# Attention A of a hybrid layer: projections two steps ahead of the copies that empty them, key copies one step later, output bias tile by tile

## The chip, the core and the metric

The kernel runs on one core of a Trainium2 chip. A core has four engines that compute here: TensorE (PE, matrix products into PSUM), VectorE (DVE), ScalarE (ACT) and GpSimd (POOL); SyncE (SP) issues transfers. Each engine works through its own instructions in order, and they wait for each other on semaphores. The metric is the device time of one launch in microseconds (us), median over runs.

## The reference, cut to what matters

The layer is x + attention A, + a mixture of experts, + attention B, + a mixture of experts, each on the normalised x. The change touches attention A alone, on 2 sequences of 1024 tokens, 512 channels:

```python
x = conv_general_dilated(inputs, conv_w, padding='SAME') + conv_b      # 3 taps, to q, k, v of width W = 128
q, k, v = (part.reshape(N * nb, 128, 128) for part in jnp.split(x, 3, axis=-1))   # 16 blocks of 128 tokens
qh = einsum('btd,dhe->bthe', q, wq) + bq      # 16 heads of 64
kh = einsum('btd,dhe->bthe', k, wk) + bk
vh = einsum('btd,dhe->bthe', v, wv) + bv
p  = softmax(where(causal, einsum('bqhe,bkhe->bhqk', qh / 8, kh), NEG_INF))
o  = einsum('bhqk,bkhe->bqhe', p, vh)
return (einsum('bqhe,hed->bqd', o, wo) + bo) @ proj_w + proj_b      # added to x
```

## The kernel before, in words

The program runs its stages one after the other: convolution, attention A, experts, attention B, experts. Attention A holds x in SBUF (`x_sb`, 16 tiles of 128 tokens), and q, k and v of the convolution (`qkvT`).

**Steps.** The stage is a loop over 64 steps (`ALL_STEPS`). A step handles 4 of the 16 heads of one block of 128 tokens, so a block takes 4 steps, and two blocks make a duo of 8 steps; there are 8 duos. Each engine has this loop written out in its own order, and semaphores tie them together. In an even step PE makes the scores of two steps at once (`score_pair`, L605) and the values for 8 heads (`values`, products L71 to L73 with `a_wv_hi`). DVE adds the mask (L498), takes the maximum (L500), the reciprocal of the sums of the step before (L507) and the scaled maximum (`a_shift`, L510). ACT takes the exponential (L441), POOL multiplies with the reciprocal (L569, the scaling), PE transposes the result three steps later (L641), ACT copies the transposes (`a_probT`, L430), and in odd steps PE multiplies them with the values (L653) and DVE copies that (`a_o`, L521). Once a block PE applies `wo` (L664; in the odd step of every second pair of steps) and, two steps later, `proj_w` (L670), and DVE adds the result to x (L529).

**Projections.** Queries and keys of a duo come from 8 products (`project(g, p)`: p even for queries, p odd for keys; six matmuls each, a split into high and low parts, L71 to L73 with `a_split_hi`). ACT copies a query product to `a_qh` with its bias (`q_out`, L402, two operations), DVE a key product to `a_kh` (`k_out`, L475, two operations). Behind the first duo all projections share PSUM bank 3 (`pair_ps`), so that each product waits for the copies of the one before: a key product for `qh`, a query product for `kh`. During duo g the loop makes the projections of duo g + 1: one at the end of each step of PE. In the odd step ACT copies the queries of the even step, ahead of its exponentials, and DVE copies the keys of the same odd step as nearly its last work of the step:

```python
if u < ALL_STEPS and g + 1 < DUOS and u % 2 == 1:
    k_out(g + 1, u % DUO_STEPS)
```

At the start of a duo the scores wait for all its copies. Ahead of the loop stand the splits of the weights into high and low parts (L83 on ACT, L88 on DVE), the 8 projections of duo 0 over four banks, and their copies.

**Output bias.** POOL adds `proj_b` to x ahead of the results of L670: four tiles in one operation (128x2048, L563) at the start and then every 16 steps. Between its scalings it also sums weights for a later stage (L551, L557).

Of the kernel before, what the change touches and what calls it, by code (L numbers as in the profile page):

```python
# [11 lines left out]
ALU = mybir.AluOpType  # L12
AX_X = mybir.AxisListType.X

P = 128
SEQS, LEN, DM = 2, 1024, 512
# [4 lines left out]
GT = GROUP // P  # L21
# [8 lines left out]
BLOCK_STEPS = HA // HPS  # L30
# [4 lines left out]
DUO_STEPS = 2 * BLOCK_STEPS  # L35
DUOS = TILES // 2
ALL_STEPS = TILES * BLOCK_STEPS
# [272 lines left out]
def attention_a_stage(nc, psum, sem, x_sb, ident, qkvT, pre, entry, dram):  # L310
    with ExitStack() as ctx:
# [27 lines left out]
        s = {n: sem("a_" + n) for n in names.split()}  # L339
# [25 lines left out]
        PV = TURN + 1  # L365
        WO, Y = PV + 2, PV + 4
        FIRST_BANKS = (3, 0, 1, 2)

        def duo(u):
            return u // DUO_STEPS  # L370
# [12 lines left out]
        @block.scalar  # L383
        def _(act):
            act.wait_ge(pre["in"], pre["total"])

            def split(g):
                if g >= 2:
                    act.wait_ge(s["projected"], DUO_STEPS * (g - 1))
                take_hi(act, s_hi[:, g % 2, :, :], qkvT[:, 0:2, DUO * g:DUO * (g + 1)]).then_inc(s["hi"], 1)  # L390

            def split_values(g):
                if g >= 2:
                    act.wait_ge(s["v_done"], DUO_STEPS // 2 * (g - 1))
                take_hi(act, sv_hi[:, g % 2, :], qkvT[:, 2, DUO * g:DUO * (g + 1)]).then_inc(s["vhi"], 1)

            def q_out(g, p):

                act.wait_ge(s["projected"], DUO_STEPS * g + p + 1)
                for a in range(2):  # L400
                    t = p // 2 * 2 + a
                    act.activation(qh[:, g % 2, t, :], pair_ps(g, p)[:, a, :], ACT.Identity,  # L402
                                   bias=pre["bq"][:, t:t + 1]).then_inc(s["qh"], 1)

            for w in range(2):
                take_hi(act, wqk_hi[:, w, :], pre["wqk"][:, w, :]).then_inc(s["w_hi"], 1)
            split(0)
            split_values(0)
            take_hi(act, wv_hi[:, :], pre["wva"][:, :]).then_inc(s["w_hi"], 1)
            split(1)  # L410
            act.wait_ge(s["bias_made"], 1)
            act.activation(obias[:, :], out_ps[:, 0:1], ACT.Identity, bias=pre["bo"][:, 0:1]).then_inc(s["bias_ready"], 1)
            for p in range(0, DUO_STEPS, 2):
                q_out(0, p)

            for u in range(ALL_STEPS + Y):
                g = duo(u)
                if u < ALL_STEPS and u % 2 == 0:

                    k = u // 2  # L420
                    act.wait_ge(s["v_done"], k + 1)
                    if k >= HALVES:
                        act.wait_ge(s["pv_done"], k - HALVES + 1)
                    act.activation(v[:, k % HALVES, :], v_ps, ACT.Copy).then_inc(s["v_ready"], 1)
                if TURN <= u < ALL_STEPS + TURN:
                    t = u - TURN
                    act.wait_ge(s["probs_turned"], t + 1)
                    if t >= 4:
                        act.wait_ge(s["pv_done"], (t - 4) // 2 + 1)
                    act.activation(probT[:, t % 4, :], turn_ps[t % 2], ACT.Copy).then_inc(s["probT_ready"], 1)  # L430
                if u < ALL_STEPS and g + 1 < DUOS and u % 2 == 1:
                    q_out(g + 1, u % DUO_STEPS - 1)
                if u < ALL_STEPS:

                    act.wait_ge(s["shift"], u + 1)
                    if u >= 2:

                        act.wait_ge(s["rsum_ready"], u - 1)
                    for m in range(HPS):
                        e = prob[:, u % 4, m, :]  # L440
                        act.activation(e, e, ACT.Exp, bias=shift[:, u % 2, m:m + 1], scale=SCALE_A,  # L441
                                       accum_out=sums[:, u % 2, m:m + 1]).then_inc(s["exp_done"], 1)
                if u < ALL_STEPS and g + 2 < DUOS and u % DUO_STEPS == 1:
                    split(g + 2)
                if u < ALL_STEPS and g + 1 < DUOS and u % DUO_STEPS == 3:
                    split_values(g + 1)
                if is_block_end(u - WO):
                    b = (u - WO) // BLOCK_STEPS
                    act.wait_ge(s["wo_done"], b + 1)
                    if b >= 2:  # L450
                        act.wait_ge(s["y_done"], b - 1)
                    act.activation(oT[:, b % 2, :], out_ps[:, 0:P], ACT.Identity,
                                   bias=obias[:, 0:1]).then_inc(s["oT_ready"], 1)
                if u == ALL_STEPS:
                    entry.root(act, 0, 0, AHEAD_GROUPS[0])

        @block.vector
        def _(dve):
# [11 lines left out]
            def k_out(g, p):  # L470

                dve.wait_ge(s["projected"], DUO_STEPS * g + p + 1)
                for a in range(2):
                    t = p // 2 * 2 + a
                    dve.tensor_scalar(kh[:, g % 2, t, :], pair_ps(g, p)[:, a, :], pre["bk"][:, t:t + 1], None,  # L475
                                      ALU.add).then_inc(s["kh"], 1)
# [13 lines left out]
            for u in range(ALL_STEPS + Y + 1):  # L490
                g = duo(u)
# [16 lines left out]
                if u < ALL_STEPS:  # L508
                    dve.wait_ge(s["max_ready"], u + 1)
                    dve.tensor_scalar(shift[:, u % 2, :], mx[:, u % 2, :], -SCALE_A, None, ALU.mult).then_inc(s["shift"], 1)  # L510
                if u < ALL_STEPS and g + 2 < DUOS and u % DUO_STEPS == 2:
                    split(g + 2)
                if u < ALL_STEPS and g + 1 < DUOS and u % DUO_STEPS == 4:
# [2 lines left out]
                if 0 < t < ALL_STEPS and t % 2:  # L516
                    k, b = t // 2, t // BLOCK_STEPS
# [5 lines left out]
                if is_block_end(u - Y - 1):  # L523
                    b = (u - Y - 1) // BLOCK_STEPS
                    dve.wait_ge(s["y_done"], b + 1)
                    if b % GT == 0:
                        dve.wait_ge(s["pb_added"], b // GT + 1)
                    xt = x_sb[:, b:b + 1, :]
                    dve.tensor_tensor(xt, xt, out_ps.unsqueeze(1), ALU.add).then_inc(s["y_added"], 1)  # L529
                if u < ALL_STEPS and g + 1 < DUOS and u % 2 == 1:  # L530
                    k_out(g + 1, u % DUO_STEPS)
                ahead = u - (ALL_STEPS - STEPS)
                if 0 <= ahead < GT * AHEAD_GROUPS[0]:
                    dve.wait_ge(s["y_added"], ahead + 1)
# [9 lines left out]
        @block.gpsimd  # L544
        def _(pool):
            def head_sum(g, k, part, i):

                if part < 2:
                    if part == 0:
                        pool.wait_ge(entry.sums["wp_in"], 16 * g + 16)  # L550
                    pool.tensor_tensor(wp[:, 2 * part, :], wp[:, 2 * part, :], wp[:, 2 * part + 1, :],  # L551
                                       ALU.add).then_inc(entry.sums["wsum1"], 1)
                else:
                    pool.wait_ge(entry.sums["wsum1"], 2 * g + 2)
                    if i:
                        pool.wait_ge(entry.sums["out"][k], 16 * i)
                    pool.tensor_tensor(wp[:, QPG + k, :], wp[:, 0, :], wp[:, 2, :], ALU.add).then_inc(entry.sums["wsum"], 1)  # L557

            pool.wait_ge(pre["in"], pre["total"])
            for i in range(GROUPS):  # L560

                xg = x_sb[:, GT * i:GT * (i + 1), :]
                pool.tensor_tensor(xg, xg, pre["proj_b"][:, :].unsqueeze(1).broadcast_to([P, GT, DM]), ALU.add).then_inc(s["pb_added"], 1)  # L563
                for u in range(STEPS):
                    if u % 2 == 0 and 2 <= u < 14:
                        head_sum(2 * i + (u - 2) // 6, (u - 2) // 6, (u // 2 - 1) % 3, i)
                    pool.wait_ge(s["rsum_ready"], STEPS * i + u + 1)
                    p = prob[:, u % 4, :, :]
                    pool.tensor_tensor(p, p, rsum[:, u % 2, :].unsqueeze(2).broadcast_to([P, HPS, P]), ALU.mult).then_inc(s["normed"], 1)  # L569

        @block.tensor
        def _(pe):
# [48 lines left out]

            for p in range(DUO_STEPS):
                project(0, p)

            for u in range(ALL_STEPS + Y + 1):
                g = duo(u)
# [29 lines left out]
                if is_block_end(u - WO):  # L656
                    b = (u - WO) // BLOCK_STEPS
# [9 lines left out]
                if is_block_end(u - Y):  # L667
                    b = (u - Y) // BLOCK_STEPS
                    pe.wait_ge(s["oT_ready"], b + 1)
                    pe.matmul(out_ps, oT[:, b % 2, :], pre["proj_w"][:, :], start=True, stop=True).then_inc(s["y_done"], 1)  # L670
                if u < ALL_STEPS and g + 1 < DUOS:
                    project(g + 1, u % DUO_STEPS)

# [1280 lines left out]
```

## Time and profile before

| | |
|---|---|
| median of 3 runs | 1326.49 us (1326.28 to 1328.42) |
| the profiled execution | 1334.33 us, span 1332.5 us |
| mean granted clock of PE in it | 0.932 |
| busy share: PE, PE weight load, DVE, ACT, POOL | 86%, 70%, 59%, 34%, 29% |
| attention A | from about 124 us to 392 us |
| POOL scalings L569 | 64, mean 1111 ns |
| ACT exponentials L441 | 256, mean 398 ns |

The numbers come from one execution. A row of a timeline is one instruction or several alike that follow each other: start, duration (from the first start to the last end), engine, line, output<-input, count, and in brackets the idle time of the engine before it with what ended it. A row of windows lists for a stretch its length and each engine's busy time in it. The ends of matmuls are modelled. Line numbers are those of the kernel before.

### The profile page before, as it was taken

The page shows a single profiled execution, that of the slowest core. Times are in us where ns is not written, and L with a number is a line of the kernel's source. Part 1 is how long each engine was busy: PE and PEld are TensorE (multiplying, and loading weights), DVE is VectorE, ACT ScalarE, POOL GpSimd, SP SyncE. Part 2 cuts the span into 40 slices and gives each one's busy share as a digit, 9 for nine tenths or more (in the row PEclk, how much of TensorE's full clock was granted, in tenths as well). Part 3 has the DMA queues.
Part 4 walks back from the last instruction along what each step waited for, and adds up shares of the span by engine and source line. Part 5 has one row for each costly group of instructions (what it writes and reads, how often), then busy time and mean ns, then how long its engine had stood idle before and what let it go on. Part 6 is the DMA issues. An engine that isn't in the chain of part 4 may idle for free. (4 is left out here: it accounts for less than half of the span.)

```text
span 1332.5 us, 20090 instructions
## 1 busy us (share of the span) xinstructions
PE 1146.5 (86%) x6762; PEld 937.4 (70%) x6762; DVE 790.1 (59%) x1472; ACT 454.3 (34%) x1211; POOL 390.0 (29%) x338
## 2 busy tenths in 40 slices
PE   6998799999878799769999999999999998379910
PEld 5886677778754589648778888888888885279900
DVE  6301567687867344468586566666566677645444
ACT  3201677777752444234331112111121102154400
POOL 3001245354420545054012213222132100155256
PEclk9998799999998889979999999999999998679965
DMA  7000020211118566464021112111121003467567
GB/s 288 0 0 32 0 80 2 80 41 41 41 65 300 186 223 209 155 177 113 25 87 48 48 32 64 44 38 61 31 63 33 23 1 129 174 212 237 179 206 243
DMA packets 57385, 133.73 MB, mean 100 GB/s; under 512 B 9799, under 2 KB 10055, under 8 KB 56144
## 3 DMA queue, kind: packets, MB, share of 16 engines
q1 hardware_dynamic: 44656, 98.98, 21.8%
q0 software_dynamic: 12640, 33.58, 8.9%
q8 instruction: 54, 0.88, 0.3%
q14 instruction: 35, 0.29, 0.1%
HBM read 101.06 MB, written 39.32 MB: 105 GB/s over the span
## 5 line engine op out<-in xcount | busy, mean ns | idle before, releaser
L1742 DVE SCALAR_TENSOR_TENSOR x_sb<-psum,h_small,x_sb 128x512 f32<-128x512 f32 x256 | 191.6, 748 | 15.7 <-DVE x_sb L1742 0.7
L956 POOL DMA_INDIRECT f_xg<-xn,f_idx x94 | 99.4, 1057 | 174.1 <-DVE f_idx L1117 92.5
L569 POOL TENSOR_TENSOR a_prob<-a_prob,a_rsum 128x512 f32<-128x512 f32 x64 | 71.1, 1111 | 139.1 <-DVE a_rsum L507 139.1
L1292 PE MATMUL psum<-f_gu,f_xT 128*128 x752 | 109.6, 293 | 0.5
L1292 PEld LDWEIGHTS psum<-f_gu,f_xT 128*128 128x128 f32 x752 | 100.3, 207 | 4.8 <-issue 3.3
L71 PE MATMUL psum<-h_q_hi,b_xT_hi 128*128 128x512 f32 x256 | 101.5, 396 | 1.6 <-DVE h_q_lo L88 1.6
L441 ACT ACTIVATE a_prob<-a_prob,a_shift 128x128 f32<-128x128 f32 x256 | 99.4, 398 | 9.5 <-DVE a_shift L510 9.3
L73 PE MATMUL psum<-h_q_hi,b_xT_lo 128*128 128x512 f32 x256 | 100.0, 391 | 0.0
L72 PE MATMUL psum<-h_q_lo,b_xT_hi 128*128 128x512 f32 x256 | 99.8, 390 | 0.0
L1013 ACT ACTIVATE f_xT<-psum 128x512 f32<-128x512 f32 x94 | 55.9, 595 | 87.3 <-PE psum L1277 87.2
L1729 DVE TENSOR_TENSOR spare<-psum,spare 128x512 f32<-128x512 f32 x64 | 44.3, 691 | 69.1 <-PE psum L73 69.1
L1679 ACT ACTIVATE h_small<-h_small 128x4 f32<-128x4 f32 x64 | 13.1, 204 | 198.7 <-DVE h_small L1731 198.7
L1277 PE MATMUL psum<-ident,f_xg 128*128 128x128 f32 x376 | 62.9, 295 | 20.6 <-ACT f_xT L1013 11.8
L1277 PEld LDWEIGHTS psum<-ident,f_xg 128*128 128x128 f32 x376 | 50.6, 153 | 33.7 <-issue 13.0
L1171 DVE COPY f_yo<-psum 128x512 f32<-128x512 f32 x94 | 62.0, 683 | 14.3 <-PE psum L1318 13.0
L88 POOL TENSOR_TENSOR h_kv_lo<-f_raw,h_kv_hi 128x512 fp32r<-128x512 f32 x14 | 17.8, 1295 | 151.5 <-ACT h_kv_hi L83 151.5
L71 PE MATMUL psum<-c_xnT_hi,c_w_hi 128*128 128x512 f32 x144 | 58.3, 405 | 2.2 <-DVE c_xnT_lo L88 2.2
L71 PE MATMUL psum<-a_split_hi,a_wqk_hi 128*128 128x256 f32 x128 | 42.6, 333 | 18.5 <-ACT a_qh L402 12.9
L88 DVE TENSOR_TENSOR f_hT_lo<-psum,f_hT_hi 128x512 fp32r<-128x512 f32 (+1 forms) x24 | 16.3, 680 | 70.7 <-ACT f_hT_hi L83 70.7
L73 PE MATMUL psum<-c_xnT_hi,c_w_lo 128*128 128x512 f32 x144 | 57.6, 400 | 0.0
L72 PE MATMUL psum<-c_xnT_lo,c_w_hi 128*128 128x512 f32 x144 | 57.3, 398 | 0.0
L71 PEld LDWEIGHTS psum<-h_q_hi,b_xT_hi 128*128 128x128 f32 x256 | 48.1, 188 | 11.8 <-DVE h_q_lo L88 1.8
(234 smaller groups left out, 2924.0 us busy)
## 6 DMA issues: line engine op xcount, KB each, us to landing
y<-f_yo SPq DMA_DIRECT2D x94, 256.0 KB, 2.3
f_raw<-in_wB SPq DMA_DIRECT2D x80, 256.0 KB, 2.7
f_raw<-in_wpT SPq DMA_DIRECT2D x8, 1024.0 KB, 5.2
f_yo<-in_down SPq DMA_DIRECT2D x16, 512.0 KB, 5.2
f_gu<-in_gate_up SPq DMA_DIRECT2D x8, 896.0 KB, 9.6
xn<-f_xg SPq DMA_DIRECT2D x24, 256.0 KB, 3.4
out<-x_sb SPq DMA_DIRECT2D x8, 512.0 KB, 4.0
x_sb<-in_x SPq DMA_DIRECT2D x3, 1024.0 KB, 12.7
```

What stands on the lines that cost most here:

```text
L71: pe.matmul(out, w_hi, x_hi, start=first, stop=False)
L72: pe.matmul(out, w_hi, x_lo, start=False, stop=False)
L73: return pe.matmul(out, w_lo, x_hi, start=False, stop=last)
L441: act.activation(e, e, ACT.Exp, bias=shift[:, u % 2, m:m + 1], scale=SCALE_A, accum_out=sums[:, u % 2, m:m + 1]).then_inc(s["exp_done"], 1)
L569: pool.tensor_tensor(p, p, rsum[:, u % 2, :].unsqueeze(2).broadcast_to([P, HPS, P]), ALU.mult).then_inc(s["normed"], 1)
L956: pool.indirect_dma_start(out=xg[:, j % RING, :], out_offset=None, in_=xn_d, in_offset=bass.IndirectOffsetOnAxis(ap=idx[:, j:j + 1].bitcas ...
L1013: act.activation(xTs[:, j % XT, :], xt_ps[j % 2], ACT.Copy).then_inc(s["xTs"], 1)
L1171: dve.tensor_copy(yo[:, j % STORES, :], y_ps[j % 3]).then_inc(s["yo"], 1)
L1277: ins = pe.transpose(xt_ps[j % 2][:, k * P:(k + 1) * P], xg[:, j % RING, k * P:(k + 1) * P], ident[:, :])
L1292: ins = pe.matmul(gu_ps[q % 2][:, j % QUAD, :], xTs[:, j % XT, k * P:(k + 1) * P], gu[:, ds(expert[j], 1), k * PAIR:(k + 1) * PAIR].squeez ...
L1729: dve.tensor_tensor(prod[:, b, :, :], q, keys, ALU.mult).then_inc(s["prod"], 1)
L1742: dve.scalar_tensor_tensor(xt, psum[:, 4 + r, :], prob[:, t % 2, r:r + 1], xt, ALU.mult, ALU.add).then_inc(s["o_added"], 1)
```

## The change

Four things change in attention A.

- The projections of duos 1 to 7 are numbered through, n = 0 to 55 (`later(n)`). PE makes products 0 and 1 ahead of the loop, and product u + 2 at the end of step u.
- ACT still copies queries in odd steps at the same place; these are now of product u + 1, which PE made in the step before. The first query copies stand ahead of the loop.
- DVE copies keys in even steps, right behind `a_shift`, and no longer at the end of the odd steps. In step u it copies product u + 1, which PE made in step u - 1.
- POOL adds `proj_b` to one tile (128x512) at the start of every fourth step. Each addition of a result to x waits for its tile's.

The waits inside `project` are not changed.

```diff
+        LATER = DUO_STEPS * (DUOS - 1)
+        LEAD = 2
+        def later(n):
+            return 1 + n // DUO_STEPS, n % DUO_STEPS
...
             for p in range(0, DUO_STEPS, 2):
                 q_out(0, p)
+            q_out(*later(0))
...
-                if u < ALL_STEPS and g + 1 < DUOS and u % 2 == 1:
-                    q_out(g + 1, u % DUO_STEPS - 1)
+                if u % 2 == 1 and u - 1 + LEAD < LATER:
+                    q_out(*later(u - 1 + LEAD))
...
                     dve.tensor_scalar(shift[:, u % 2, :], mx[:, u % 2, :], -SCALE_A, None, ALU.mult).then_inc(s["shift"], 1)
+                if u % 2 == 0 and u - 1 + LEAD < LATER:
+                    k_out(*later(u - 1 + LEAD))
...
-                    if b % GT == 0:
-                        dve.wait_ge(s["pb_added"], b // GT + 1)
+                    dve.wait_ge(s["pb_added"], b + 1)
...
-                if u < ALL_STEPS and g + 1 < DUOS and u % 2 == 1:
-                    k_out(g + 1, u % DUO_STEPS)
...
             for i in range(GROUPS):
-
-                xg = x_sb[:, GT * i:GT * (i + 1), :]
-                pool.tensor_tensor(xg, xg, pre["proj_b"][:, :].unsqueeze(1).broadcast_to([P, GT, DM]), ALU.add).then_inc(s["pb_added"], 1)
                 for u in range(STEPS):
+                    if u % BLOCK_STEPS == 0:
+                        xt = x_sb[:, GT * i + u // BLOCK_STEPS, :]
+                        pool.tensor_tensor(xt, xt, pre["proj_b"][:, :], ALU.add).then_inc(s["pb_added"], 1)
...
             for p in range(DUO_STEPS):
                 project(0, p)
+            for n in range(LEAD):
+                project(*later(n))
...
-                if u < ALL_STEPS and g + 1 < DUOS:
-                    project(g + 1, u % DUO_STEPS)
+                if u + LEAD < LATER:
+                    project(*later(u + LEAD))
```

The next two pieces are DVE's order in steps 0 to 2 of the loop, with what each instruction waits for (`a_projected` counts PE's products, `a_scored` its scores). Before:

```order
L498 TENSOR_TENSOR a_prob<-psum,p_mask 128x512 [waits a_scored]
L500 TENSOR_REDUCE a_mx<-a_prob 128x4 [waits a_masked]
L510 TENSOR_SCALAR a_shift<-a_mx 128x4 [waits a_max_ready]
L498 TENSOR_TENSOR a_prob<-psum,p_mask 128x512 [waits a_scored]
L500 TENSOR_REDUCE a_mx<-a_prob 128x4 [waits a_masked]
L507 RECIPROCAL a_rsum<-a_sums 128x4 [waits a_exp_done]
L510 TENSOR_SCALAR a_shift<-a_mx 128x4 [waits a_max_ready]
L475 TENSOR_SCALAR a_kh<-psum,p_bk 128x256 [waits a_projected]
L475 TENSOR_SCALAR a_kh<-psum,p_bk 128x256
L498 TENSOR_TENSOR a_prob<-psum,p_mask 128x512 [waits a_scored]
```

And now (L482 is the key copy, L505 the mask, L517 the shift):

```order
L505 TENSOR_TENSOR a_prob<-psum,p_mask 128x512 [waits a_scored]
L507 TENSOR_REDUCE a_mx<-a_prob 128x4 [waits a_masked]
L517 TENSOR_SCALAR a_shift<-a_mx 128x4 [waits a_max_ready]
L482 TENSOR_SCALAR a_kh<-psum,p_bk 128x256 [waits a_projected]
L482 TENSOR_SCALAR a_kh<-psum,p_bk 128x256
L505 TENSOR_TENSOR a_prob<-psum,p_mask 128x512 [waits a_scored]
L507 TENSOR_REDUCE a_mx<-a_prob 128x4 [waits a_masked]
L514 RECIPROCAL a_rsum<-a_sums 128x4 [waits a_exp_done]
L517 TENSOR_SCALAR a_shift<-a_mx 128x4 [waits a_max_ready]
L505 TENSOR_TENSOR a_prob<-psum,p_mask 128x512 [waits a_scored]
```

The two key copies moved from behind the odd step's shift to behind the even step's, between the masks of a pair.

PE's order from the end of duo 0's projections on; of each product only the first matmul on `a_wv_hi` or `a_wqk_hi` that waits is shown. Before:

```order
L605 MATMUL psum<-a_kh,a_qh 128x128 [waits a_kh,a_qh]
L605 MATMUL psum<-a_kh,a_qh 128x128 x7
L71 MATMUL psum<-a_wv_hi,a_vsplit_hi 128x512 [waits a_w_lo,a_vlo]
...
L71 MATMUL psum<-a_split_hi,a_wqk_hi 128x256 [waits a_qh,a_lo]
...
L71 MATMUL psum<-a_split_hi,a_wqk_hi 128x256 [waits a_qh]
...
L605 MATMUL psum<-a_kh,a_qh 128x128 [waits a_masked]
```

And now (L611 is the score product):

```order
L71 MATMUL psum<-a_split_hi,a_wqk_hi 128x256 [waits a_qh,a_lo]
...
L71 MATMUL psum<-a_split_hi,a_wqk_hi 128x256 [waits a_qh]
...
L611 MATMUL psum<-a_kh,a_qh 128x128 [waits a_kh,a_qh]
L611 MATMUL psum<-a_kh,a_qh 128x128 x7
L71 MATMUL psum<-a_wv_hi,a_vsplit_hi 128x512 [waits a_w_lo,a_vlo]
...
L71 MATMUL psum<-a_split_hi,a_wqk_hi 128x256 [waits a_kh]
...
L71 MATMUL psum<-a_split_hi,a_wqk_hi 128x256 [waits a_qh]
...
L611 MATMUL psum<-a_kh,a_qh 128x128 [waits a_masked]
```

Two projections stand ahead of the first scores, and the query product of the pair then waits for key copies (`a_kh`), which here stand in the same pair of steps.

## Rows read from the trace of the kernel before

**Rows 1.** Windows of pairs: us; busy us (instructions) by engine; clock, DMA share, GB/s

```profile
165.40:173.36 7.96, 5.64 (x56) 4.75 (x56) 5.60 (x13) 5.93 (x25) 3.27 (x3) 1.00 0.21 54
...
173.36:182.20 8.84, 8.84 (x71) 7.75 (x71) 3.86 (x9) 5.54 (x22) 3.32 (x3) 0.81 0.26 102
...
235.04:242.32 7.28, 7.28 (x71) 6.50 (x71) 4.40 (x10) 5.17 (x21) 3.28 (x3) 1.00 0.33 136
...
242.32:249.20 6.88, 6.63 (x59) 5.02 (x58) 5.76 (x12) 5.72 (x23) 3.75 (x3) 1.00 0.01 2
...
256.48:264.44 7.96, 6.69 (x59) 5.04 (x58) 5.45 (x13) 5.77 (x24) 2.08 (x2) 1.00 0.39 150
...
271.72:279.93 8.21, 6.96 (x59) 5.05 (x58) 7.08 (x14) 7.08 (x29) 5.82 (x5) 1.00 0.00 0
...
331.83:340.28 8.45, 6.98 (x59) 5.06 (x58) 7.38 (x15) 6.68 (x28) 5.35 (x5) 1.00 0.00 0
...
347.55:355.57 8.02, 6.70 (x58) 5.04 (x58) 6.74 (x16) 6.22 (x26) 3.27 (x3) 1.00 0.21 33
...
361.82:367.14 5.32, 5.02 (x46) 3.54 (x45) 4.14 (x10) 4.38 (x18) 2.43 (x3) 1.00 0.01 3
```

**Rows 2.** Timeline of PE at the stage's start: start, duration, instruction, [idle before it]

```profile
132.06 0.55 PE L71 MATMUL psum<-a_split_hi,a_wqk_hi 128*128 128x256 f32 x1 [5.51 <-DVE a_split_lo L88]
...
141.01 1.16 PE L605 MATMUL psum<-a_kh,a_qh 64*128 64x128 f32 x16 [1.06 <-DVE a_kh L475]
```

**Rows 3.** Timeline of PE in pair 13 (from 242.32)

```profile
242.32 1.16 PE L605 MATMUL psum<-a_kh,a_qh 64*128 64x128 f32 x16
...
244.58 0.36 PE L71 MATMUL psum<-a_split_hi,a_wqk_hi 128*128 128x256 f32 x1
...
245.37 0.60 PE L641 MATMUL psum<-ident,a_prob 128*128 128x128 f32 x4
...
248.30 0.38 PE L71 MATMUL psum<-a_split_hi,a_wqk_hi 128*128 128x256 f32 x1 [0.25 <-ACT a_qh L402]
```

**Rows 4.** Timeline of PE at the start of pair 16

```profile
264.44 1.16 PE L605 MATMUL psum<-a_kh,a_qh 64*128 64x128 f32 x16 [1.02 <-issue]
```

**Rows 5.** Timeline of POOL: bias additions of four tiles, a scaling

```profile
124.57 4.52 POOL L563 TENSOR_TENSOR x_sb<-x_sb,p_proj_b 128x2048 f32<-128x2048 f32 x1 [102.16 <-POOLq L94]
...
268.24 4.54 POOL L563 TENSOR_TENSOR x_sb<-x_sb,p_proj_b 128x2048 f32<-128x2048 f32 x1
...
272.74 1.04 POOL L569 TENSOR_TENSOR a_prob<-a_prob,a_rsum 128x512 f32<-128x512 f32 x1
```

**Rows 6.** Timeline of DVE beside those of POOL: shift, key copies

```profile
269.28 3.53 DVE L510 TENSOR_SCALAR a_shift<-a_mx 128x4 f32<-128x4 f32 x1
...
273.33 0.86 DVE L475 TENSOR_SCALAR a_kh<-psum,p_bk 128x256 f32<-128x256 f32 x2
```

**Rows 7.** Timeline of DVE: split, pairs 12 and 13, a duo end

```profile
140.78 0.68 DVE L88 TENSOR_TENSOR a_split_lo<-qkvT,a_split_hi 128x512 fp32r<-128x512 f32 x1
...
236.28 0.69 DVE L498 TENSOR_TENSOR a_prob<-psum,p_mask 128x512 f32<-128x512 f32 x1 [1.33 <-PE psum L605]
...
237.80 0.68 DVE L529 TENSOR_TENSOR x_sb<-x_sb,psum 128x512 f32<-128x512 f32 x1
...
242.43 0.88 DVE L475 TENSOR_SCALAR a_kh<-psum,p_bk 128x256 f32<-128x256 f32 x2 [1.69 <-PE psum L73]
...
263.46 0.88 DVE L475 TENSOR_SCALAR a_kh<-psum,p_bk 128x256 f32<-128x256 f32 x2 [1.41 <-PE psum L73]
```

**Rows 8.** Timeline of ACT: query copies of an odd step

```profile
247.41 0.83 ACT L402 ACTIVATE a_qh<-psum,p_bq 128x256 f32<-128x256 f32 x2
```

**Rows 9.** Line L88 on DVE ahead of the loop: ns min/median/max, starts

```profile
L88 DVE TENSOR_TENSOR a_wqk_lo<-p_wqk,a_wqk_hi x2: 1211/2832/4452, 125.7 to 130.1; 128x1024 fp32r<-128x1024 f32 x2
```

**Rows 10.** Window of a later stage around a long idle time of PE

```profile
656.00:666.00 10.00, 7.57 (x34) 5.89 (x34) 3.88 (x6) 3.31 (x6) 0.00 (x0) 1.00 0.25 79
```

**Rows 11.** Timeline of PE in that window

```profile
660.23 0.50 PE L71 MATMUL psum<-b_dT_hi,h_kv_hi 128*128 128x512 f32 x1 [2.43 <-DVE h_kv_lo L88]
```

## The prediction

> **What bounds the kernel now.** I read the profile's page first, then the windows by pair of steps, then the timelines of TensorE (PE), VectorE (DVE), ScalarE (ACT) and GpSimd (POOL) inside one pair. The stage that the change touches is attention A; it works in pairs of steps (score steps u and u+1, u even), 32 pairs, and I number the pairs 0 to 31. A pair begins where PE starts its score products. The pairs start at 141.01 us (pair 0), 173.36 (pair 4), 235.04 (pair 12), 331.83 (pair 25), 355.57 (pair 28) [rows 1, 2, 5]. In a settled pair PE is the bound: in one with the output product (even pairs, 7.28 us) it is busy for 7.28 us of it, in one with the last projection (odd pairs, 6.88 us) for 6.63 us [rows 1]. Its small idle times have four sources. An odd pair waits 0.25 us for the query copies of ACT [rows 3]. The last pair of each duo (8 steps, pairs 3, 7, 11, ...) waits about 1 us at its end for the last key copies: 7.96 us and not 6.88 [rows 1, 4]. Where POOL adds the output bias to four tiles at once (4.54 us), a 128x4 operation of DVE that takes 0.17 us elsewhere takes 3.53 us, and the pair takes 8.21 or 8.45 us [rows 1, 5, 6]. And the clock granted to PE was 0.81 in pair 4, which took 8.84 us [rows 1].
>
> **The change part by part.** *The key copies.* PE still has one PSUM bank for all projections behind the first duo, so the query product of an even step waits until the key copies of the product before it have emptied the bank. Today these copies stand at the end of DVE's odd step: they start at 242.43, 0.11 us after the pair's start (242.32), run 0.88 us, and are over at 243.31, while PE reaches the query product only at 244.58, 2.26 us into the pair: no wait [rows 3, 7]. Now they stand in DVE's even step, behind mask, maximum and shift, and these need the scores of the same pair. In the pair from 235.04 the mask starts at 236.28 and the operation behind the shift at 237.80, 2.76 us into the pair [rows 1, 7]. There the key copies will start; they end at 2.76 + 0.86 = 3.62 us, and PE goes on 0.10 us later (263.46 + 0.88 = 264.34, scores at 264.44) [rows 4, 7], at 3.72 us and not 2.26. That is 1.46 us, and 0.03 for the restart (a product takes 0.79 us from the transposes on [rows 3], some 0.82 behind a wait): **1.49 us of new wait in each pair with a query product in its even step**, and on PE it is queued ahead of the transposes, the products with the values and everything else of the pair. Nothing can fill it, PE works in order. The products now run from pair 0 to pair 26: 27 pairs, not 28, as two products stand ahead of the first scores.
>
> What of it lies beside other work: in pairs 0 to 3 the chain over ACT is the limit and not PE. Pair 0 has no transposes, and its odd query copies come behind the exponentials: +0. In pair 1 the transposes shift behind the wait and ACT copies them ahead of the queries: I take +0.8 us. Pairs 2 and 3 lose part of the wait in their own idle time, and pair 3 loses its 1.08 us at the duo's end. For the four together I take 0, between -2 and +4. In pairs 4 to 26 PE is the limit and the whole wait counts: 23 x 1.49 = **+34.3 us**. No other engine becomes the bound: the busiest, ACT, has 5.72 us of work in an odd pair (7.08 in the fullest) of what is then 8.12 [rows 1]. The odd product needs the queries' copies: transposes done near 5.1 us, their copy and the queries' (0.83 us [rows 8]) near 6.5, while PE gets there at 5.7 + 1.5 = 7.2. So the 0.25 us wait of the odd pairs goes: 11 x 0.25 = **-2.8 us** (pairs 5 to 25).
>
> *Two products ahead.* The last key copies of a duo are now made one pair before its first scores, so the wait at the duo's end goes: 7.96 - 6.88 = 1.08 us in pairs 7, 11, 15, 19 and 23 (each 7.96 us long), **-5.4 us**. Pair 27 has no products left; a pair of that kind takes 5.32 us, and it takes 8.02 today: **-2.7 us** [rows 1]. In their place two products stand ahead of the first scores. The first waits for DVE's second split (140.78 + 0.68 = 141.46 [rows 7]), and then: 0.10 restart, 0.90 product (248.30 to the next scores at 249.20), 0.83 query copies, 0.10 handovers, 0.90 product: 144.3, where the scores start at 141.01 today: **+3.3 us** [rows 2, 3, 8].
>
> *The output bias by tile.* Ahead of the loop POOL's first addition (124.57, 4.52 us) holds up the first of the two 128x1024 subtractions of DVE: one took 4.45 us, the other 1.21, and PE waits for what is behind them, 5.51 us until 132.06 [rows 2, 5, 9]. A 128x512 addition is a quarter of this, 1.1 us, and over at 125.7, when DVE begins: 4.45 - 1.21 = **-3.2 us**. The three other long additions cost pairs 9, 17 and 25 (8.21, 8.21 and 8.45 us long): 8.21 - 6.88 = 1.33 twice and 8.45 - 6.88 = 1.57 once [rows 1]: **-4.2 us**. The sixteen short ones stand in POOL's even steps, between scalings of 1.04 us; one can hold DVE's odd shift for about 1 us, and this shift has some 1.5 us more room than today. POOL has 3.75 us of work in a pair of 8.1 [rows 1]. Cost 0; if that cover failed, it would be 16 x 1 us at most.
>
> *POOL beside the key copies.* In their new place POOL's scaling begins beside the key copies, since the reciprocal that releases it stands just ahead of the shift. DVE's shift was held for 3.5 us by POOL at 269.28, but two key copies took 0.86 us from 273.33, no more than elsewhere, while POOL scaled from 272.74 to 273.78 [rows 5, 6]; I take no block (the other end is rival D). The Trainium skill (SBUF — State Buffer, "Who interferes with whom") says that VectorE and GpSimd share one port pair which the first takes for its whole instruction, and that scalar operations on tensors can be of the kind that takes it: by that rule alone, D would be the sum. It adds that an operation with at most one SBUF input outside such a mode doesn't contend, and with that the trace agrees.
>
> *The clock.* Pair 4 followed on pair 3, in which PE was idle for 2.3 us (busy 5.64 of 7.96), and took 8.84 us at clock 0.81 [rows 1]. That idle time changes, so I count 7.28 + 1.49 for pair 4: **-1.6 us**.
>
> *Sum:* +34.3 - 2.8 - 5.4 - 2.7 + 3.3 - 3.2 - 4.2 - 1.6 = **+17.7 us**. All behind the stage only shifts. The profiled execution took 1334.33 us (span 1332.5), so its like would take 1352; the median of the runs is 7.84 us lower at 1326.49, and this step adds to it as well: **1344.2 us**, 1.3% slower. Each error of 0.1 us in the wait is 2.3 us.
>
> **The rivals.** *A: the wait is hidden, and the kernel is faster.* If PE reached the query product no earlier than the key copies are over, the 34.3 us and the 0.8 of pair 1 would go and all savings stand, 17.7 - 35 = -17, 1309 us. For it speaks only that the idle times which go are real. It decides where the key copies end before 2.26 us of the pair; they can't start before the mask (1.24 us) and the maximum are done, and only values and transposes stand between scores and product. I give it 0.06.
> *B: the clock falls.* A longer idle time in each pair could cost PE its clock (2.4 GHz granted at 1.00, 1.2 at 0.5). Pair 4 shows the price, 1.56 us for one such stretch. In half of the 27 pairs: +21 us, 1365; in all, 1386. Against it: an idle time of 2.43 us ahead of 660.23 left the clock at 1.00 [rows 10, 11], and so did the idle times of pair 25, 1.5 us in sum [rows 1]; for it: pair 4. I give 0.10. The Trainium skill (TensorE: Matmul & The Clock Gate, "Loop structure matters more than you think") warns of a long wait ahead of each group of products and says that copies beside dense products don't matter. By it B is the case where the new wait counts as long; rows 10 and 11 show none at 2.43 us.
> *C: half the wait.* The ends of matmuls are modelled in the profile, so a pair of 7.28 us that is busy for 7.28 can hold idle time that the wait would take the place of. If it were half, 0.7 us: 23 x 0.7 = 16 us less, 1328, no change. Against it: even and odd pairs differ by what their products differ, and the 5.32 us of a pair without projections are as full. 0.05.
> *D: POOL blocks the copies.* The second key copy of each pair is held until POOL's scaling of 1.04 us is over: 27 x 1 us more, 1371. The row at 273.33 is against it. 0.04.
>
> **How the numbers follow.** The forecast has 0.75: with the start and the first pairs at their bounds and the wait at 1.3 to 1.7 us it spans 1336 to 1353. The range for 8 in 10 reaches on towards B, as that side is the heavier: 1335 to 1362. Faster by more than 0.2% (2.7 us, about what a measurement of this kernel can tell) is A and a little of C: 0.07. Within 0.2%: the rest of C, 0.04. Slower: 0.89.
>
> **What the profile will show.** In the timeline of PE, the first matmul of the query product idles 1.4 to 1.5 us for the key copies (DVE), 3.7 us into each pair; even pairs take about 8.8 us and odd ones 8.1; no wait ahead of the scores at a duo's start, none of 3 us in DVE's shift; PE's first projection 3.2 us earlier, first scores near 141; last pairs as before. Wrong it is if the key copies start sooner than 2.7 us into the pair, or if pairs stay near 7.1 us in the mean; if the clock in windows of settled pairs is below 1.00, B holds.

## The result and the profile after

The changed kernel took 1346.52 us (median of 4 runs, 1342.66 to 1348.00) where the kernel before took 1327.45 (4 runs, 1326.28 to 1328.42): a ratio of 1.014, 95% interval 1.0115 to 1.0165. It is 19.1 us slower; 17.7 had been forecast (1344.2 us). Its profiled execution took 1345.48 us with a span of 1343.7.

Most of it stands in one line of the profile's page. This is a group of costly instructions of the changed kernel: line, engine, operation, output<-input, count | busy us, mean ns | idle time before it and what ended it.

```profile
L71 PE MATMUL psum<-a_split_hi,a_wqk_hi 128*128 128x256 f32 x128 | 46.3, 362 | 41.9 <-DVE a_kh L482 33.5
```

Of the 41.9 us that PE idles ahead of the first matmuls of the projections, 33.5 now end with DVE's key copies, for which these matmuls never waited before. The windows of pairs (columns as in [rows 1]) are those of pair 4, a duo's first, of pairs 12 and 13, and of pairs 25 and 27:

```profile
173.86:182.62 8.76, 7.54 (x73) 6.54 (x72) 4.54 (x11) 6.80 (x27) 4.51 (x4) 1.00 0.30 115
...
240.38:249.15 8.77, 7.56 (x72) 6.55 (x72) 5.64 (x12) 6.40 (x25) 4.51 (x4) 1.00 0.30 120
249.15:256.99 7.84, 6.63 (x58) 5.14 (x58) 5.31 (x12) 5.36 (x22) 3.76 (x3) 1.00 0.00 0
348.95:356.78 7.83, 6.62 (x58) 5.13 (x57) 5.74 (x13) 5.28 (x21) 3.33 (x3) 1.00 0.00 0
...
365.55:370.87 5.32, 5.02 (x46) 3.54 (x46) 3.99 (x9) 3.14 (x12) 2.28 (x2) 1.00 0.00 0
```

Even pairs went from 7.28 to 8.76 or 8.77 us and odd ones from 6.88 to between 7.83 and 7.90, at the full clock. The long pairs of [rows 1] are gone: 25 is as short as 13, and 27 has the length of a pair without projections. The timelines of pair 13 show the wait and its cause. PE:

```profile
249.15 1.16 PE L611 MATMUL psum<-a_kh,a_qh 64*128 64x128 f32 x16
...
251.05 0.60 PE L649 MATMUL psum<-ident,a_prob 128*128 128x128 f32 x4
252.86 0.39 PE L71 MATMUL psum<-a_split_hi,a_wqk_hi 128*128 128x256 f32 x1 [1.21 <-DVE a_kh L482]
...
256.99 1.16 PE L611 MATMUL psum<-a_kh,a_qh 64*128 64x128 f32 x16
```

DVE in the same pair, its mask, shift and key copies:

```profile
250.41 0.69 DVE L505 TENSOR_TENSOR a_prob<-psum,p_mask 128x512 f32<-128x512 f32 x1 [3.06 <-PE psum L611]
...
251.86 0.17 DVE L517 TENSOR_SCALAR a_shift<-a_mx 128x4 f32<-128x4 f32 x1
251.94 0.87 DVE L482 TENSOR_SCALAR a_kh<-psum,p_bk 128x256 f32<-128x256 f32 x2
```

And POOL's scaling beside them:

```profile
251.99 1.04 POOL L575 TENSOR_TENSOR a_prob<-a_prob,a_rsum 128x512 f32<-128x512 f32 x1 [4.25 <-DVE a_rsum L514]
```

The key copies start 2.79 us into the pair and end at 252.81; the query product starts at 252.86, 3.71 us into the pair, where it stood at 2.26 before [rows 3]. DVE, meanwhile, sat idle for 3.06 us ahead of the mask. In the last 1.26 us of them, from the pair's start on, the key product was already done, and its copies take only 0.87 us.

The stage's last product starts at 405.81 in this profile and at 390.42 in the first one of the kernel before: attention A grew by 15.4 us.

### The profile page after: what moved, and what is told of

It reads as the page before. It is cut to its first block and busy times, and to the rows that moved or that the text cites. A ratio compares the mean times of both kernels' runs of the same rounds, so it can differ in the third digit from the quotient of the medians.

```text
span 1343.7 us, 20114 instructions
## 1 busy us (share of the span) xinstructions
PE 1143.8 (85%) x6762; PEld 932.2 (69%) x6762; DVE 779.5 (58%) x1472; ACT 457.7 (34%) x1211; POOL 389.8 (29%) x350
## 5 line engine op out<-in xcount | busy, mean ns | idle before, releaser
L575 POOL TENSOR_TENSOR a_prob<-a_prob,a_rsum 128x512 f32<-128x512 f32 x64 | 66.6, 1041 | 152.3 <-DVE a_rsum L514 152.2
L1300 PEld LDWEIGHTS psum<-f_gu,f_xT 128*128 128x128 f32 x752 | 97.4, 202 | 5.0 <-issue 3.5
L505 DVE TENSOR_TENSOR a_prob<-psum,p_mask 128x512 f32<-128x512 f32 x64 | 43.8, 684 | 74.3 <-PE psum L611 74.2
L71 PE MATMUL psum<-a_split_hi,a_wqk_hi 128*128 128x256 f32 x128 | 46.3, 362 | 41.9 <-DVE a_kh L482 33.5
L71 PEld LDWEIGHTS psum<-a_split_hi,a_wqk_hi 128*128 128x128 f32 x128 | 25.5, 199 | 52.7 <-DVE a_kh L482 31.1
L88 POOL TENSOR_TENSOR h_kv_lo<-f_raw,h_kv_hi 128x512 fp32r<-128x512 f32 x14 | 17.8, 1295 | 151.4 <-ACT h_kv_hi L83 151.4
```

The source lines that it names most:

```text
L71: pe.matmul(out, w_hi, x_hi, start=first, stop=False)
L1300: ins = pe.matmul(gu_ps[q % 2][:, j % QUAD, :], xTs[:, j % XT, k * P:(k + 1) * P], gu[:, ds(expert[j], 1), k * PAIR:(k + 1) * PAIR].squeez ...
```

## The experiments

Theory T: the time is PE's wait for key copies that stand behind the scores of the same pair. Rivals: R1, the cost is in another part (the two early products, the sixteen short additions, DVE's changed order); R2, it is the clock. All times are medians, and each ratio is against the kernel before on the same chip. Differences between two experiments, or to the changed kernel, can cross chips; on these the kernel before took 1327.0 to 1328.6 us.

**Key copies ahead of the mask.** The changed kernel with one statement moved, on DVE:

```diff
+                if u % 2 == 0 and u - 1 + LEAD < LATER:
+                    k_out(*later(u - 1 + LEAD))
                 if u < ALL_STEPS:
                     scores = score_ps[u % 2].rearrange("p (h k) -> p h k", h=HPS)
...
-                if u % 2 == 0 and u - 1 + LEAD < LATER:
-                    k_out(*later(u - 1 + LEAD))
                 if u < ALL_STEPS and g + 2 < DUOS and u % DUO_STEPS == 2:
```

> The changed kernel, but DVE's key copies stand ahead of the mask in the even step instead of behind its shift; all else as changed. Theory T (the changed kernel loses its time in PE's wait for key copies that need the scores of the same pair): the query product never waits for keys, even pairs are 7.3 us again (8.76 in the changed kernel), odd ones 6.9 (7.87), the waits at a duo's end stay away, so 12 x 1.48 + 11 x 0.98 = 28.6 us less than the changed kernel, near 1318 us and some 10 below the kernel before. Rival R1 (the DVE order with the key copies between the masks is harmless, the loss comes from the two products ahead or from the sixteen short bias additions): stays within 5 us of the changed kernel's 1346.5. Rival R2 (the loss is PE's clock after longer idle times): granted clock of the settled pairs below 1.00 in the changed kernel and 1.00 here.

Measured: 1315.12 us, ratio to the kernel before 0.9896 (0.9873 to 0.9918), 31 us less than the changed kernel where 28.6 were expected (by the profiles the stage itself ends 27.0 us sooner). Windows of pairs 12 and 13:

```profile
232.24:239.52 7.28, 7.28 (x73) 6.50 (x72) 5.28 (x12) 5.75 (x25) 4.45 (x4) 1.00 0.42 163
239.52:246.40 6.88, 6.62 (x59) 5.01 (x58) 5.76 (x12) 5.73 (x23) 3.82 (x4) 1.00 0.00 0
```

All pairs from 4 to 26 have these two lengths, 7.28 and 6.88, and pair 27 has 5.32. The place of the key copies alone made the change slow: with the same early products and short additions the kernel is 12 us faster than before. R1 falls as the cause of the loss, and R2 with it: the settled pairs had the full clock in the changed kernel too.

**The same DVE order, the wait filled on PE.** PE makes the even step's query product behind the odd step's value products:

```diff
                     ins.then_inc(s["pv_done"], 1)
+                if u % 2 and u - 1 + LEAD < LATER:
+                    project(*later(u - 1 + LEAD))
...
-                if u + LEAD < LATER:
+                if u % 2 and u + LEAD < LATER:
                     project(*later(u + LEAD))
```

> The changed kernel with DVE, ACT and POOL untouched; PE makes the even step's query product only behind the odd step's transposes and value products, so that it has 1.5 us of other work while the key copies run. Theory T: the wait is covered, pairs of about 7.5 (even) and 6.9 us (odd), some 25 us less than the changed kernel, 1320 to 1323. If instead DVE's order itself were the cost (the mask of the odd step 0.8 us later, exponentials and scalings behind it late), DVE's rows stay as they are and so does the time, near 1346.

Measured: 1321.41 us, ratio 0.9951 (0.9932 to 0.9969). Windows of pairs 12 and 13:

```profile
235.01:242.67 7.66, 7.36 (x73) 6.51 (x72) 5.64 (x12) 5.76 (x24) 4.51 (x4) 1.00 0.40 156
242.67:249.74 7.07, 6.70 (x58) 5.01 (x57) 5.22 (x12) 6.07 (x24) 3.77 (x3) 1.00 0.00 0
```

PE's timeline in pair 12, from the transposes to the query product:

```profile
236.92 1.04 PE L649 MATMUL psum<-ident,a_prob 128*128 128x128 f32 x8
238.26 1.09 PE L661 MATMUL psum<-a_probT,a_v 128*64 128x128 f32 x16 [0.30 <-ACT a_probT L437]
239.28 0.38 PE L71 MATMUL psum<-a_split_hi,a_wqk_hi 128*128 128x256 f32 x1
```

The query product no longer waits for DVE, although DVE works in the order of the changed kernel. Each pair keeps some 0.3 us in which the value products wait for a copy by ACT. Against the first experiment's pairs (7.28 and 6.88) 0.38 and 0.19 us are left, and this wait is in them; so DVE's order by itself costs at most that. What cost the 1.48 us was PE standing in line behind DVE.

**The output bias by tile, alone.** The kernel before with only the hunks of POOL and of the wait for `pb_added`.

> The kernel before with the output bias by tile and nothing else of the change. By the sum of the prediction: 3.2 us from DVE's first subtraction and 4.2 us from the three pairs that a long addition held up, 7.4 us less than before, near 1320. Rival: the sixteen short additions hold DVE's shifts in the tight pairs of this kernel and give part back (less than 4 us gained), or the addition ahead of the loop alone counts (3.2).

Measured: 1321.59 us, ratio 0.9962 (0.9947 to 0.9976): 5.4 us less than before (3.2 to 7.0 by the interval), 7.4 expected. Windows of pair 4 and pair 9:

```profile
170.11:177.37 7.26, 7.26 (x71) 6.50 (x71) 3.85 (x9) 5.17 (x21) 4.45 (x4) 1.00 0.33 133
...
206.78:213.67 6.89, 6.63 (x58) 5.02 (x58) 5.76 (x12) 5.74 (x23) 3.76 (x3) 1.00 0.01 2
```

In its trace the terms are there as worked out: first scores at 137.76, 3.25 us sooner than 141.01, pair 9 at 6.89 and not 8.21. Pair 4 also kept its clock in this execution, 7.26 us for 8.84, behind a pair 3 as long as before. The stage is 8.9 us shorter in this profile than in the first one of before. The median gains less than the sum, and its interval leaves out 7.4; where the rest goes is not shown.

**The changed kernel with the bias of four tiles at once.** The same hunks undone in the changed kernel.

> The changed kernel with the output bias of four tiles at once again. The addition ahead of the loop holds up DVE's subtraction again: +3.2 us. The three long ones hold a 128x4 shift of DVE up to 3.5 us; with some 1.5 us more room in each pair about 2 us of each shows, or nothing where the room is enough: +3 to +9 us over the changed kernel, 1350 to 1355. If long additions cost the same 1.3 to 1.6 us each as before: +7.4.

Measured: 1348.79 us, 2.3 us above the changed kernel and below the 1350 to 1355 expected; ratio to before 1.0159 (1.0135 to 1.0183), which overlaps the changed kernel's 1.0115 to 1.0165. DVE's shift in pair 8:

```profile
216.16 2.81 DVE L517 TENSOR_SCALAR a_shift<-a_mx 128x4 f32<-128x4 f32 x1
```

POOL's long addition beside it:

```profile
214.39 4.55 POOL L570 TENSOR_TENSOR x_sb<-x_sb,p_proj_b 128x2048 f32<-128x2048 f32 x1
```

The windows of pairs 8 and 9:

```profile
210.55:219.32 8.77, 7.56 (x72) 6.54 (x72) 7.44 (x12) 4.43 (x17) 5.93 (x3) 1.00 0.01 2
219.32:227.16 7.84, 6.63 (x58) 5.13 (x58) 5.55 (x13) 7.39 (x31) 4.38 (x4) 1.00 0.00 0
```

DVE is held for 2.81 us and neither pair is longer than without (8.77, 7.84): the room that the new wait makes swallows all of it. Beside the wait the short additions in the loop are worth nothing. The one ahead of the loop still brings PE's first projection forward (its idle time ahead of that is 5.56 us here and 2.09 in the changed kernel), but whether the whole kernel gains by it is not clear: 2.3 us between the medians is within their spread, and the stage ends at 409.15 here, at 405.81 and 408.94 in the two profiles of the changed kernel.

**Key copies later still.** The changed kernel with `k_out` moved from behind the shift to the end of DVE's even step, behind the splits and the addition to x.

> The changed kernel with DVE's key copies still later: at the end of the even step, behind the split (0.8 us, steps 2 of a duo), the values' split (0.35, steps 4) and the addition to x (0.6, every fourth step). Theory T: PE's wait grows by what is put ahead in just that pair, so within a duo the pairs grow by 0.6, 0.8, 0.95 and 0 us, 8.76 becoming 9.4 and 9.7, 7.84 becoming 8.6 and the last staying 7.89; over 23 pairs some 13 us more than the changed kernel, near 1359. If the wait is not what sets the pair, the pairs keep their lengths.

Measured: 1369.96 us, ratio 1.0316 (1.03 to 1.0331): 23 us above the changed kernel, and not 13. Windows of pairs 5 and 7 (steps 2 and 6 of a duo) and of 13 and 14 (steps 2 and 4):

```profile
184.24:194.22 9.98, 8.17 (x58) 6.52 (x58) 5.14 (x12) 5.76 (x23) 3.81 (x3) 0.83 0.01 2
205.43:213.32 7.89, 6.58 (x59) 5.13 (x58) 4.54 (x11) 5.28 (x21) 2.08 (x2) 1.00 0.08 30
...
262.82:271.26 8.44, 6.63 (x59) 5.13 (x58) 5.14 (x12) 5.31 (x22) 3.82 (x3) 1.00 0.00 0
271.26:282.55 11.29, 9.15 (x72) 7.98 (x71) 5.96 (x13) 6.31 (x25) 4.73 (x4) 0.85 0.32 97
```

PE's wait in these four pairs:

```profile
188.55 0.58 PE L71 MATMUL psum<-a_split_hi,a_wqk_hi 128*128 128x256 f32 x1 [1.81 <-DVE a_kh L482]
209.23 0.36 PE L71 MATMUL psum<-a_split_hi,a_wqk_hi 128*128 128x256 f32 x1 [1.31 <-DVE a_kh L482]
267.13 0.38 PE L71 MATMUL psum<-a_split_hi,a_wqk_hi 128*128 128x256 f32 x1 [1.81 <-DVE a_kh L482]
275.90 0.39 PE L71 MATMUL psum<-a_split_hi,a_wqk_hi 128*128 128x256 f32 x1 [2.14 <-DVE a_kh L482]
```

At the full clock the pairs grow by what was put ahead: 7.84 to 8.44, and 7.89 stays 7.89 where nothing was. But with waits of 1.81 and 2.14 us the granted clock fell in nine of the 23 settled pairs (0.83 to 0.85), and these grew by 2.1 to 2.5 us in place of 0.6 to 0.95. By the profile pairs 4 to 26 grew by 25.7 us, some 11.6 of it by the longer waits themselves and 14 in the nine pairs at the lower clock. This is rival B of the prediction, one step further than the change goes.

**Query copies ahead of the transposes' copy.** The first experiment's kernel, and on ACT:

```diff
+                if u % 2 == 1 and u - 1 + LEAD < LATER:
+                    q_out(*later(u - 1 + LEAD))
                 if TURN <= u < ALL_STEPS + TURN:
...
-                if u % 2 == 1 and u - 1 + LEAD < LATER:
-                    q_out(*later(u - 1 + LEAD))
```

> Keys ahead of the mask as in the first experiment, and ACT's query copies ahead of its copy of the transposes. In odd pairs PE waited for the query copies; these come 0.48 us sooner now. Theory: the odd pairs of 6.88 us were limited by ACT's chain and go to 6.4 (the changed kernel's odd pairs, 7.84 = 1.48 + 6.36, say the same), the even ones stay at 7.28 as PE is full there: 12 x 0.48 = 5.8 us less, near 1309. Rival: the 0.25 us that the profile shows as idle is all there is to gain (3 us less, 1312), or the copy of the transposes is late now and gives it back (1315).

Measured: 1306.52 us, ratio 0.9834 (0.9821 to 0.9848). Windows of pairs 12 and 13:

```profile
225.49:232.77 7.28, 7.28 (x73) 6.50 (x72) 5.27 (x12) 6.24 (x27) 4.43 (x4) 1.00 0.48 172
232.77:239.16 6.39, 6.39 (x58) 5.01 (x57) 5.76 (x12) 5.23 (x20) 3.62 (x4) 1.00 0.00 0
```

The odd pair's own work is 6.39 us, not 6.63. The median is some 8 us below the first experiment's and not 5.8: by the profiles 5.4 us come from the eleven settled odd pairs, as the theory has it, and pairs 0 to 3 are shorter too (28.07 us together and not 32.54), which it left out.

**The two early products inside pair 0.** As the last, with products 0 and 1 behind the first scores and values on PE, and their copies behind the first shift on DVE and the first values' copy on ACT.

> As the one with keys and queries first, but the two products ahead of the loop stand behind the first scores and values, with their copies behind the first shift (DVE) and the first values' copy (ACT). By the prediction's step on the start, the two products delay the first scores by 3.3 us: these come that much sooner, and pair 0, in which PE is idle for 3.7 us anyway, grows by less than 1 us: 2 to 3 us less than the other, 1306. Rival: the copies push the first exponentials and pair 0 grows by all of it: no difference.

Measured: 1304.95 us, ratio 0.9815 (0.9801 to 0.9829). PE's first scores come at 138.96 and not 142.75, 3.8 us sooner, but pair 0 takes 9.42 us (8.15 in the last) and pairs 1 and 2 are longer too; pair 4 starts at 170.15 and not 170.82. In its own profile 0.7 us is left, in the medians 1.6, where 2 to 3 were expected. Its median is the lowest of all, 1.8% below the kernel before, but its interval overlaps the last experiment's, so that this step gains anything is not shown.

**Both kernels once more.** The kernel before, unchanged:

> The kernel before once more, for a second profile. Its first one spans 1332.5 us where the median of its runs is 7 us lower. If the surplus is in attention A, pair 4 (8.84 us at a lower clock) or the start differ here; if it is not, attention A is as in the first profile to 2 us and the surplus lies in the expert or attention B stages, which the change doesn't touch.

Measured: 1327.7 us, span 1325.9. Its last product of the stage starts at 390.33 (390.42 in the first profile), and pair 4 again lost its clock:

```profile
173.28:182.14 8.86, 8.86 (x71) 7.77 (x72) 3.78 (x9) 5.36 (x21) 3.32 (x3) 0.81 0.26 106
```

The surplus of the first profile lies behind the stage: its span behind that product is 942.1 us, here 935.6, and 934 to 938 in the profiles of the other kernels. The changed kernel:

> The changed kernel once more, as its first four runs spread over 5 us and their median lies 19.1 us above the kernel before, where the profiles of attention A differ by 15.4 us. If the 3 to 4 us left over are the spread of the stages behind, the new median lies nearer 1343 and the profile shows attention A as in the first one to 0.5 us per ten pairs; if they belong to the changed kernel, the median stays at 1346 to 1347 and the profile shows where: attention A longer than in its first profile, or the stages behind above the 936 us that the other kernels show.

Measured: 1347.99 us (5 runs), ratio 1.0155 (1.0134 to 1.0175). The settled pairs are as before (8.75 and 7.83), the stages behind take 936 us, but attention A ends 3.1 us later than in the first profile. All of that is in the start: the first scores come 1.2 us later (143.08 and not 141.91), and these are pairs 0 to 2,

```profile
143.08:152.44 9.36, 5.97 (x33) 4.74 (x32) 3.84 (x9) 5.88 (x21) 1.04 (x1) 0.68 0.01 2
152.44:161.40 8.96, 6.64 (x36) 5.14 (x35) 4.62 (x11) 5.51 (x22) 3.76 (x3) 0.69 0.00 0
161.40:169.67 8.27, 6.66 (x56) 5.58 (x55) 5.82 (x12) 4.98 (x19) 4.60 (x4) 0.89 0.00 0
```

where the first profile had 8.73, 8.29 and 7.43 us at 0.70, 0.81 and 1.00. The granted clock is low at the start of the loop in the kernel before as well (0.86, 0.71 and 0.80 in pairs 0 to 2), and how long it stays low differs between executions: in the changed kernel's two these three pairs take 24.45 and 26.59 us. So attention A grew by 15.4 us in one profile of the changed kernel and by 18.5 in the other (last product at 408.94), and the medians by 19.1 and 20.7. The 2 to 4 us between stay open: no profile places them. They are of the size by which the stages behind differ between profiles of any of these kernels.

## Why the prediction was right, and where it was off

**The key copies: right, in mechanism and size.** Forecast were a start 2.76 us into the pair, PE at 3.72 and 1.49 us more per pair. Measured: 2.79, 3.71 and 1.48 to 1.49 in even pairs (8.76 or 8.77 after 7.28). Two experiments take this wait away in different ways, and each takes the loss with it; a third makes it longer, and the pairs grow. Only the idle time that the profile names, 1.21 us, reads smaller than what the pair loses (the row of the weight loads at 252.86 shows 1.45): the modelled end of the transposes covers the rest, as 251.05 + 0.60 = 251.65 is when they end by the model, while the product could have started 2.26 us into the pair, at 251.41.

**The 0.25 us of the odd pairs: the step that failed.** The sum gave back 11 x 0.25 us, and odd pairs were to take 8.12 us. They take 7.83 to 7.90 (mean 7.86), which is 2.8 us less over the eleven. The mechanism was right, the wait for the query copies went, but its size had been read from the matmul row of [rows 3], whose start is measured against a modelled end of the matmul before. The row of the weight loads (PEld) at the same place shows more. First the kernel before (pair 13), then the kernel with query copies first (pair 15), in which the odd pair is full:

```profile
248.30 0.19 PEld L71 LDWEIGHTS psum<-a_split_hi,a_wqk_hi 128*128 128x128 f32 x1 [1.08 <-ACT a_qh L402]
```

```profile
251.92 0.19 PEld L71 LDWEIGHTS psum<-a_split_hi,a_wqk_hi 128*128 128x128 f32 x1 [0.59 <-ACT a_qh L408]
```

Of the 1.08 us, 0.59 are there when the pair is full (by the model the two 512-column products before it are then still running), so the real wait was 0.49: 6.88 - 0.49 = 6.39, as measured, and 6.39 + 1.48 = 7.87.

**Waits at a duo's end, and pair 27: right.** Pairs 7, 11, 15, 19 and 23 have the length of the other odd pairs to 0.07 us, and pair 27 takes 5.32 us as forecast.

**The start: too small a term.** The bias addition ahead of the loop gave what was forecast. PE's idle time ahead of its first projection went from 5.51 us to 2.09, and DVE's two subtractions take 2.36 us together where they took 5.59; the projection itself moved from 132.06 to 129.16. The two early products cost 3.8 us ahead of the first scores, by the two fastest kernels' profiles (142.75 and 138.96), 3.3 forecast. The first scores came at 141.91 and 143.08, against 141.1 forecast, and pairs 0 to 3 took 31.95 and 34.09 us against 32.35, with 0 forecast. The kernel before varies about as much in both, 141.01 and 143.03 and then 32.35 and 30.25 us, but its pair 4 starts at 173.36 and 173.28, that of the changed kernel at 173.86 and 177.17. Start and first pairs together: +0.1 forecast, +0.5 and +3.8 measured. The clock is low in this stretch, for a time that differs between executions; that the waits there bring it down is likely but not shown, and the forecast had only bounded it.

**The long additions: right for the kernel before, worth nothing here.** Alone they gave back the three pairs. Behind the wait they would have cost nothing (8.77 and 7.84 us in the experiment with long additions), so the -4.2 of the sum is right as a difference of two kernels, but no merit of this part: the new wait bought it already.

**The clock of pair 4: right as taken**, 8.76 us at 1.00. **POOL beside the key copies (rival D): did not happen.** DVE's copies took 0.87 us from 251.94 while POOL scaled from 251.99, and none of them was held (count, ns min/median/max, first and last start):

```profile
L482 DVE TENSOR_SCALAR a_kh<-psum,p_bk x56: 474/476/478, 145.4 to 368.7; 128x256 f32<-128x256 f32 x56
```

The Trainium skill (SBUF — State Buffer, "Who interferes with whom") says that an operation of VectorE with at most one SBUF input, outside the modes that use two ports, does not contend with GpSimd. The trace agrees for these copies, which read PSUM: 474 to 478 ns each. The 128x4 shift, which reads and writes SBUF, was held for up to 2.81 us in the experiment with long additions.

**Rival A** fell with the wait's size, **C** too: an even pair had no hidden idle time. **Rival B** did not happen in the settled pairs at an idle time of 1.21 to 1.30 us by the profile, but in the experiment with later key copies it did in four of ten pairs at 1.81 us and in five of six at 2.14.

The miss of the odd pairs (-2.8) and that of the start (+0.4 and +3.7) have opposite signs: 17.7 becomes 15.3 and 18.6, and attention A grew by 15.4 and 18.5 us in the two profiles. So the terms account for the stage. That 17.7 also came so near to the 19.1 us between the medians is in part luck, as 2 to 4 us of these stand in no profile.

## What to carry to other kernels

When a copy that frees a buffer is moved, ask two things: what its engine must finish ahead of it in its new place, and whether any of that depends on the engine that waits for the buffer. A copy of work that is long done belongs ahead of the instruction that needs fresh work, here ahead of the mask, where DVE idled for 3 us anyway; the same early products and short additions then made a kernel 1% faster in place of 1.4% slower. And read a PE wait from the weight-load row as well as from the matmul row.

## What the runs showed of the hardware that was not expected

A wait that is repeated in each pair can cost PE its clock, and between no effect and a large one lies less than 1 us. Waits of 1.21 to 1.30 us once a pair left the granted clock at 1.00 in all 23 settled pairs of the changed kernel. With 1.81 us it held in six of ten pairs (pair 13 took 8.44 us) and not in the other four (pair 5 took 9.98 us at 0.83); with 2.14 us it fell in five of six. This kernel lost 23 us against the changed one, where the longer waits themselves account for some 12. Yet before 660.23 an idle time of 2.43 us had left it at 1.00 [rows 10, 11], so the length of one wait does not settle it; what does was not tried.
